# 114 of 384 layer-1 weight units cast to bf16 in DRAM ahead of their use, in a two-layer kernel on eight cores

### What does this kernel compute?

```python
# layer 0
xn = _layernorm(x, axis=-1)
s = _L0_attn_ref(xn, ...)              # scan: S = lam*S + k v^T; o = q S; RMS norm; @ o_w.T
out = _expert(xn, Wg_s, Wu_s, Wd_s)    # silu(x @ Wg.T) * (x @ Wu.T) @ Wd.T
for e in range(8):                     # top-2 of sigmoid(logits)
    out = out + cw[..., e:e + 1] * _expert(xn, Wg[e], Wu[e], Wd[e])
x = x + s * _silu(out)
# layer 1
xn = _layernorm(x, axis=-1)
s = _L1_attn_ref(xn, Wq, Wk, Wv, Wo, ...)           # 16 heads, causal softmax
slots = jnp.einsum('bnd,bnes->besd', x, dispatch)   # 16 experts x 64 slots
gate = jax.nn.gelu(jnp.einsum('besd,edf->besf', slots, Wg) + bg, approximate=False)
up = jnp.einsum('besd,edf->besf', slots, Wu) + bu
eout = jnp.einsum('besf,efo->beso', gate * up, Wd) + bd
g = _silu(jnp.einsum('bns,bso->bno', combine, eout))
x = x + s * g
```

### What was edited?

A new DRAM tensor `w1p_d` holds bf16 copies of 114 of the 384 units: `pre_unit` spreads them evenly over units 48 to 383. Each copy is a DMA from DRAM to DRAM on GpSimd's queue that casts. Sixteen are issued among the scatters in the shared tiles, sixteen in the later shared tiles between the first and second load of the output projection's weights, two in each of the first nineteen routed tiles, eight in each of the last four, and twelve after the first eight loads of the ring. The ring then loads those units from `w1p_d` instead of `w1_in`, into the same slots. SyncE waits once more for the attention weights' copies, ahead of its first load from them.

```diff
--- before.py
+++ after.py
@@ -34,6 +34,7 @@
 NSLOT = NRT * TT
 SBIG = 16384.0
 WBIG = 65536.0
+NPRE = 114
 NRING = 8
 
 
@@ -47,6 +48,11 @@
         if self.now != name:
             s.preload_act_table_set(name)
             self.now = name
+
+
+def pre_unit(k):
+
+    return 48 + k * 336 // NPRE
 
 
 def main_order():
@@ -151,6 +157,7 @@
     s_d = nc.dram_tensor("s_d", [TOK, D], F32, kind="Internal").ap()
     wat_d = dbf("wat_d", [128, 32768])
     se_d = dbf("se_d", [E1 * S1, D])
+    w1p_d = dbf("w1p_d", [NPRE * 128, 2048])
     comb_d = dbf("comb_d", [TOK, E1 * S1])
     eout_d = dbf("eout_d", [E1 * S1, D])
     def df32(name, shape):
@@ -295,6 +302,13 @@
             s_so = [sem(f"s_so{i}") for i in range(2)]
 
             s_wat = sem("s_wat")
+            s_pre, pre0 = s_con, 32
+
+            def pre_cast(g, k):
+                q, w = pre_unit(k) // 6, pre_unit(k) % 6
+                g.dma_start(out=w1p_d[k * 128:(k + 1) * 128, :],
+                            in_=w1_in[q * 128:(q + 1) * 128, w * 2048:(w + 1) * 2048]
+                            ).then_inc(s_pre, 16)
             s_sel = sem("s_sel")
             s_seb = sem("s_seb")
             s_seq = sem("s_seq")
@@ -598,6 +612,8 @@
                                 in_=xn_tm[:, t * D:(t + 1) * D], in_offset=None,
                                 bounds_check=bnd[0], oob_is_err=False
                             ).then_inc(s_sc, 16)
+                            if t % 2 == 1:
+                                pre_cast(g, (ab * NT + t) // 2)
                 block.gpsimd(l0_pool_scatter)
 
 
@@ -806,6 +822,10 @@
                     def sh_pool(g):
                         g.wait_ge(s_ix, 1)
                         for c in range(NCH):
+                            if c == 1:
+                                for k in range(16, 32):
+                                    g.wait_ge(s_pd, 17 + k)
+                                    pre_cast(g, k)
                             if c > 0:
                                 g.wait_ge(s_owb, c)
                             g.dma_start(out=owf[:], in_=owT_in[c * 128:(c + 1) * 128, :]
@@ -858,6 +878,10 @@
                                 part(j, c, 1, s_wl[c])
                                 if c > 0:
                                     down(j, c - 1)
+                                if j >= NRT - 4:
+                                    pre_cast(g, 32 + (j - NRT + 4) * 8 + c)
+                                elif c in (2, 5):
+                                    pre_cast(g, 64 + j * 2 + c // 5)
                             down(j, NCK - 1)
                             if 2 <= j < 10:
                                 a = (j - 2) * 4096
@@ -1544,17 +1568,24 @@
                 g.wait_ge(s_c3, NT)
                 for b in range(4):
                     g.wait_ge(s_x1[b], 16 * 4)
+                ahead = {pre_unit(k): k for k in range(NPRE)}
                 for i in range(6 * 64):
+                    if i == NRING:
+                        for k in range(102, NPRE):
+                            pre_cast(g, k)
                     if i >= NRING:
                         g.wait_ge(s_wf, i - NRING + 1)
                     q, w = i // 6, i % 6
-                    g.dma_start(out=unit(i), in_=w1_in[q * 128:(q + 1) * 128,
-                                                       w * 2048:(w + 1) * 2048]
-                                ).then_inc(s_wr[i % NRING], 16)
+                    src = w1_in[q * 128:(q + 1) * 128, w * 2048:(w + 1) * 2048]
+                    if i in ahead:
+                        g.wait_ge(s_pre, pre0 + 16 * NPRE)
+                        src = w1p_d[ahead[i] * 128:(ahead[i] + 1) * 128, :]
+                    g.dma_start(out=unit(i), in_=src).then_inc(s_wr[i % NRING], 16)
             block.gpsimd(m_pool)
 
             def m_sp(sy):
                 sy.wait_ge(s_dp, NCH)
+                sy.wait_ge(s_wat, 16 * 8)
                 sy.dma_start(out=wv_b, in_=wat_d[:, 16384:24576]).then_inc(s_wv, 16)
                 sy.dma_start(out=wqk[:], in_=wat_d[:, 0:2048]).then_inc(s_wq, 16)
                 for ent in order:
```

### Where does the old version spend its time?

The page is one execution under the profiler, slowest core; times in us unless marked ns, Lnnn a source line. Parts: engine busy times, 40 slices in busy tenths (PEclk is TensorE's granted clock), DMA queues, the critical chain, the costliest instruction groups (busy, mean ns, idle before and its releaser), DMA issues.

```text
span 3415.1 us, 47042 instructions; the slowest of 8 cores (3335.6 to 3415.1 us)
## 1 busy us (share of the span) xinstructions
PE 2649.5 (78%) x17474; PEld 1523.9 (45%) x17474; DVE 924.7 (27%) x1337; ACT 1061.0 (31%) x1268; POOL 855.2 (25%) x1059
## 2 busy tenths in 40 slices
PE   2999988987889979999711899856777676777469
PEld 2667745665656756677501444322222222222123
DVE  4212510322223111111156713322222222221013
ACT  3111112111111101111146423335566666566111
POOL 2011122544545534455211001111111111111100
PEclk9889989999999989999855899977877888788579
DMA  9811294959969999811298319999999999999964
GB/s 195 230 72 63 71 192 158 172 93 179 155 100 188 162 126 157 146 38 32 63 306 275 56 46 178 176 172 173 170 158 167 172 168 167 172 167 170 170 180 157
DMA packets 210091, 511.83 MB, mean 150 GB/s; under 512 B 70816, under 2 KB 84928, under 8 KB 208464
## 3 DMA queue, kind: packets, MB, share of 16 engines
q0 software_dynamic: 149824, 352.93, 63.0%
q1 hardware_dynamic: 60048, 155.89, 13.6%
HBM read 1122.85 MB, written 94.90 MB: 357 GB/s over the span
## 4 chain that ended last, share of the span: by engine, by line
PE 58%; DMA 22%; ACT 6%; issue 5%; DVE 4%; DVEq 1%; another core or an unknown queue 1%; ACTq 1%; SPq 1%; POOL 1%; POOLq 0%
PE pG L641 11%; PE pU L641 10%; PE pY L657 10%; DMA w_e<-wpk,gidx 10%; DMA ring<-w_in 7%; PE m_pa L1630 3%; PE m_pgu L1699 3%; DMA ring<-s_d 2%; PE m_pe L1730 2%; PE m_pa L1651 2%; PE m_pav L1674 2%; ACT L48 2%; ACT zoneB L1788 2%; PE t_pw L1985 2%; PE s_psl L1447 2%
## 5 line engine op out<-in xcount | busy, mean ns | idle before, releaser
L843 POOL DMA_INDIRECT w_e<-wpk,gidx x552 | 553.7, 1003 | 677.8 <-PE pU L641 393.6
L1551 POOL DMA_DIRECT2D ring<-w_in x384 | 203.2, 538 | 1193.0 <-PE m_pgu L1699 697.3
L673 ACT ACTIVATE sl<-pG 128x512 bf16<-128x512 f32 x248 | 148.1, 597 | 1114.8 <-PE pG L641 795.2
L657 PE MATMUL pY<-w_e,hb 128*128 128x512 bf16 x1984 | 481.0, 385 | 7.4 <-issue 5.8
L641 PE MATMUL pG<-xT,w_e 128*128 128x256 bf16 x2944 | 380.2, 286 | 92.5 <-DMA w_e<-wpk,gidx 81.4
L681 DVE TENSOR_TENSOR hb<-sl,pU 128x512 bf16<-128x512 bf16 x248 | 170.1, 686 | 1039.3 <-PE pU L641 776.0
L641 PEld LDWEIGHTS pG<-xT,w_e 128*128 128x128 bf16 x2944 | 297.5, 102 | 180.7 <-issue 106.9
L641 PE MATMUL pU<-xT,w_e 128*128 128x256 bf16 x2944 | 361.3, 276 | 8.4 <-issue 8.1
L1788 ACT ACTIVATE zoneB<-m_pa 128x1024 bf16<-128x1024 f32 (+1 forms) x320 | 278.5, 897 | 251.7 <-PE m_pa L1651 250.2
L641 PEld LDWEIGHTS pU<-xT,w_e 128*128 128x128 bf16 x2944 | 291.8, 99 | 49.7 <-issue 11.9
L657 PEld LDWEIGHTS pY<-w_e,hb 128*128 128x128 bf16 x1984 | 195.3, 99 | 199.2 <-issue 38.1
(11 more groups left out here) (233 smaller groups left out, 2704.6 us busy)
## 6 DMA issues: line engine op xcount, KB each, us to landing
ring<-w_in POOLq DMA_DIRECT2D x384, 512.0 KB, 16.3
ys_d<-yo SPq DMA_DIRECT2D x46, 512.0 KB
w_e<-wps POOLq DMA_DIRECT2D x24, 512.0 KB
xs_d<-zrow SPq DMA_DIRECT2D x1, 11776.0 KB, 38.0
xg<-xs_d SPq DMA_DIRECT2D x23, 512.0 KB
w_e<-wpk,gidx POOLq DMA_INDIRECT x552
xr<-x_in SPq DMA_DIRECT2D x16, 512.0 KB, 17.4
ysh_d<-yo SPq DMA_DIRECT2D x16, 512.0 KB
```

Source lines behind the costliest of these rows:

```text
L657: ins = tn.matmul(pY[tt][:, nn * 512:(nn + 1) * 512], hb[(u * 8 + c) % 3][:, k2 * TT + tt * 128: k2 * TT + tt * 128 + 128], w_e[:, w0 + k2 ...
L673: s.activation(sl[g % 2][:], pG[st % 2][:], ACT.Silu).then_inc(s_as, 1)
L843: g.indirect_dma_start(out=w_e[:, c * CKW + i * 2048:c * CKW + (i + 1) * 2048], out_offset=None, in_=wpk_in, in_offset=bass.IndirectOffset ...
L1551: g.dma_start(out=unit(i), in_=w1_in[q * 128:(q + 1) * 128, w * 2048:(w + 1) * 2048]).then_inc(s_wr[i % NRING], 16)
```

### How long did it take before?

| | |
|---|---|
| time, median of 3 runs | 3400.16 us (3399.41 to 3412.09) |
| profiled execution | 3416.66 us, span of its slowest core 3415.1 us |
| spans of the cores | 3335.6 to 3415.1 us |
| TensorE busy | 2649.5 us (78%) |
| VectorE, ScalarE, GpSimd busy | 924.7, 1061.0, 855.2 us |
| share of the chain that ended last | TensorE 58%, DMA 22%, ScalarE 6% |
| DMA, of it ring <- w_in | 511.83 MB written, of it 384 loads of 512.0 KB, 16.3 us from issue to landing |

### What did the forecast say?

The prediction took the second half to be bound by its weight ring, with the DMA engines full. From 3400 us it subtracted 120 of main-stage gain and added 40 for casts: 3320 us, range 3265 to 3380.

### What happened to the run time?

Change in run time: +1.4%.

The changed kernel takes 3449.34 us (median of 6 runs) against 3400.61 us (6 runs): ratio 1.0136, 95% interval 1.0099 to 1.0173. It is slower by 1.4%.

The account below looks back on a forecast made before the run.

Parts of the forecast that it names:

- the 40 us of the casts: First nineteen routed tiles: two casts add 6.2 us to each of six or seven expert loads, about 40 us.
- the 120 us of gain: Main stage: about 84 us directly from ring waits, the rest from a denser TensorE granted more clock; 120 us taken.
- the casts in the shared tiles, the last four routed tiles and ahead of the main stage: 32, 32 and 12 casts placed where the DMA has room; no cost for them in the sum.
- each cast costs 3.1 us of transfer: All added DRAM casts: about 3.1 us each, the time of a 512 KB unit in the full second half.
- The transfer saved: Second half, where DMA is full: 114 units save 1.4 us each, about 160 us, not all of it coming out.
- the strongest way to be slower: Main stage gains only 84 us through h; all 38 casts (117 us) delay expert loads: 3433 us; slower had chance 0.05.

### Why was the prediction wrong?

The main cause of the measured outcome is the 38 casts put two to a tile into the first nineteen routed tiles. Alone, with the ring of layer 1's weights reading f32 as before, they made the kernel 2.1% slower (3487.1 us) and the stage of the routed tiles 79 us longer. With them left out and all else of the change kept, the kernel was 1.35% faster than before (ratio 0.9865), with that stage only 6 us longer. The gain of the main stage, 49 us where 120 had been forecast, was too small to cover them. Two terms of the sum failed: the 40 us of the casts, measured 79, and the 120 us of gain, measured 49, which is the larger miss.

**That the casts in the shared tiles, the last four routed tiles and ahead of the main stage are nearly free: right, roughly.** With these 76 casts and without the other 38, the stages ahead of the main one grew by at most some 17 us in sum, and part of that is no effect of theirs. The forecast had them at nothing.

**That each cast costs 3.1 us of transfer: wrong.** The price was taken from the ring, whose loads cast f32 from DRAM into the on-chip buffer at 170 GB/s with a full queue. The new casts also write to DRAM. Where the core moved hardly anything else, they ran at 109 GB/s at a share of 0.99, which is 4.8 us each; in the routed tiles the 38 alone added 4.4 us each to the time of the DMA packets.

Why they are dearer stays open. A unit read as f32 is 1.05 MB and its bf16 form 0.52 MB: a ring load draws 1.05 MB from DRAM in 3.1 us, 340 GB/s, and a cast draws and writes 1.57 MB in 4.8 us, about 330 GB/s. These two would agree if what counted were the DRAM traffic of both directions. The Trainium skill's HBM Reference (Specifications) states about 358 GB/s effective per core when both cores of a pair stream. Both measured rates lie a little below that. But a third one doesn't fit: with 38 plain copies of a bf16 unit in place of the casts, each drew and wrote 1.05 MB in 16 packets of 1.82 us on average (core 3), one for each DMA engine, which is about 576 GB/s. So a limit on the bytes of both directions is not shown here, and it may as well be the cast or the 128 small packets that it is cut into.

**That TensorE would see about 40 us of them, as only six or seven tiles load new experts: wrong, and here the cost term failed.** The count of loads was right: 168 units, seven experts' worth, moved in the first 19 tiles of core 3 before. But a load of an expert's 24 units takes over 70 us at 3.1 us each and a tile takes some 43 us or more, so most loads reach over two tiles: more than six units (the attention's copies among them) moved during 14 of the 19. The forecast priced two casts for each load, some 13 of the 38. The 38 alone cost 79 us, and the stage grew by 98 us with all casts of the change.

The shares told how little room there was. From 520 to 1400 us the DMA engines were idle for 20% of 480 us and 10% of 400 us, 136 us in all; that stretch had to take in some 32 casts, 99 us at 3.1 us but 141 us at 4.4. Nor could the idle time be used to the full. In the median core the 38 casts added 157 us of transfer to the stage; about half of it went into idle time, and 79 us came out as a longer stage. With the 38 plain copies it was 82 us of transfer and 45 us of delay. TensorE saw it as its wait for expert weights, which went from 86 to 161 us in the median core with the 38 casts alone, and as a granted clock lowered from 0.96 to 0.93, at which the same matmuls were busy for 15 us longer.

**That the main stage gains 120 us, 84 from ring waits and 36 from a clock raised by a denser TensorE: wrong in size.** It gained 49 us. The wait for the ring fell from 84 to 39 us on core 3, not to nothing, though the DMA share fell to 0.79; most of what stays (35 us) is on units still read as f32, and why it stays at that share is not shown. The clock hardly rose: over the whole main stage it was 0.80 before and 0.81 after in the median core, and 0.81 too with the bf16 loads and almost no casts, where the main stage gained 50 us. TensorE's longest wait there is, as before, the one for the gated product `h` (117.3 us before, 119.4 after, 53 times), and those for ScalarE stayed as well, which the prediction had said. The transfer saved was more than forecast, 213 us for the 114 units in the median core against 160; the stage became only 49 us shorter, and the rest became idle time of the DMA engines.

**That the strongest way to be slower is a main stage held to its ring waits and expert loads pushed back by all the casts (3433 us): near to what happened.** It stood at a chance of 5%. It comes near in its cost, 117 us against 114 measured ahead of the main stage in the median core, of which 79 are the 38 casts'; its gain of 84 us was still too large.

The gain also flattens. 76 bf16 loads made the main stage 42 us shorter, 114 made it 49 us shorter. The last 38 bought 7 us and cost 79 or more.

### What carries over to other kernels?

Price a new transfer by a row with the same two ends: a cast from DRAM to DRAM took 4.4 to 5.0 us here where the same unit cast into the on-chip buffer took 3.1. Then hold the sum against the idle part of the DMA share in the stretch that has to take it in, not against the number of tiles that look free. Don't count on all of that idle time either: in this stage, at shares of 0.80 and 0.90, half of what was put in came out as delay. And when work is moved from a full stage to an earlier one, stop where the full stage leaves its limit: the last 38 units bought 7 us there and cost 79.

### What did the runs show of the hardware?

- A DRAM-to-DRAM cast was dearer than a cast load: 0.59 us on average for a 4096-byte packet where casts followed one another (2020 to 2050 us of core 3 after), against 0.40 in the ring. In the shared tiles (230 to 300 us, DMA share 0.85) the packets over 0.3 us, which are the casts', took 0.60 us on average, and the plain ones of 4096 bytes beside them 0.17. By the packets of a whole stage in the median core, a cast added 4.4 us in the first nineteen routed tiles, 4.7 us in the last four and 5.0 us ahead of the routed tiles.
- A 512 KB unit cast from DRAM to DRAM went as 128 packets of 4096 bytes, the same unit copied from bf16 without a cast as 16 of 32768 bytes, 1.82 us each on average on core 3.
- In the main stage the granted clock stayed at 0.81 to 0.83 whether the DMA share was 1.02, 0.95 or 0.79, with TensorE busy for 72 to 75% of the time in each.
